# Edge rows split in the first stage, and two of eight attention products moved to ScalarE

**Profiler page.** One profiled execution on the slowest core, in us unless ns is written; L12 is line 12 of the kernel. 1 busy time (PEld: TensorE's weight loads), 2 busy tenths in 40 slices (PEclk: granted clock), 3 DMA queues, 4 the chain that ended last, 5 costly groups with the idle time before them and its releaser, 6 DMA issues. The chain is left out here.

```text
span 4094.5 us, 58911 instructions
## 1 busy us (share of the span) xinstructions
PE 2771.4 (68%) x15438; PEld 1532.6 (37%) x15496; DVE 2726.9 (67%) x4526; ACT 990.8 (24%) x1853; POOL 2795.4 (68%) x2826
## 2 busy tenths in 40 slices
PE   0026307884598889989998357777777777776773
PEld 0016306773355555555555123333333333332321
DVE  3449502331366665666666289999999999999994
ACT  0415203320122222222222012222222222222220
POOL 2169863443777777777777478888888887777762
PEclk9999998775689998999989678888888888888886
DMA  1011231002566666666666111111111111111110
GB/s 48 17 42 64 93 123 52 13 8 29 125 169 171 163 168 168 165 166 171 168 161 171 40 26 23 23 23 23 23 25 23 23 23 22 22 22 23 21 26 2
DMA packets 182644, 293.25 MB, mean 72 GB/s; under 512 B 85533, under 2 KB 117006, under 8 KB 182431
## 3 DMA queue, kind: packets, MB, share of 16 engines
q0 software_dynamic: 102368, 248.55, 25.1%
q1 hardware_dynamic: 80168, 43.98, 3.9%
q10 hardware_dynamic: 54, 0.00, 0.0%
HBM read 256.72 MB, written 36.44 MB: 72 GB/s over the span
## 5 line engine op out<-in xcount | busy, mean ns | idle before, releaser
L1661 POOL DMA_INDIRECT att_hs<-h_table,att_ids x896 | 1138.7, 1271 | 273.1 <-issue 266.4
L1312 POOL DMA_INDIRECT shf_rows<-sheaf_table,shf_ids x896 | 911.3, 1017 | 298.8 <-issue 287.6
L1702 PE MATMUL att_sum_ps<-att_e,all_const 128*128 x1808 | 973.9, 689 | 137.4 <-DVE att_sum_ps L1838 137.4
L1361 PE MATMUL shf_sum_ps<-shf_rows,shf_spread_msg 128*128 x1792 | 742.3, 551 | 2.8 <-DVE shf_spread_msg L1500 2.8
L1702 PEld LDWEIGHTS att_sum_ps<-att_e,all_const 128*128 128x128 f32 x1808 | 389.8, 222 | 637.5 <-issue 621.5
L1856 DVE TENSOR_TENSOR att_e<-att_w_ps,att_hs 128x1024 f32 x448 | 525.5, 1214 | 37.0 <-issue 37.0
L1768 ACT ACTIVATE att_e<-att_e x224 | 248.2, 1155 | 985.5 <-DVE att_e L1878 985.5
L1694 PE MATMUL att_w_ps<-att_w,att_ea_t 128*128 128x512 bf16 x839 | 258.5, 408 | 293.2 <-DVE att_e L1856 288.5
L1361 PEld LDWEIGHTS shf_sum_ps<-shf_rows,shf_spread_msg 128*128 128x128 f32 x1792 | 339.0, 205 | 225.5 <-issue 78.1
L1479 DVE TENSOR_TENSOR shf_prod<-shf_v_sb,shf_own 128x256 f32 x112 | 48.0, 428 | 375.7 <-ACT shf_squares L1448 375.7
L1878 DVE TENSOR_TENSOR att_e<-att_e x112 | 286.5, 2558 | 3.9
(11 more groups left out here) (337 smaller groups left out, 3737.0 us busy)
## 6 DMA issues: line engine op xcount, KB each, us to landing
ea_parts<-adj_ea_parts SPq DMA_DIRECT2D x98, 256.0 KB
shf_rows<-sheaf_table,shf_ids POOLq DMA_INDIRECT x896
att_hs<-h_table,att_ids POOLq DMA_INDIRECT x896, 2.4
adj_ea<-in_edge_attr SPq DMA_DIRECT2D x98, 64.0 KB, 1.9
sheaf_table<-n_hot SPq DMA_DIRECT2D x25, 204.0 KB, 1.9
chunk_lists<-off_no_lists SPq DMA_DIRECT2D x2, 972.0 KB
shf_flat<-chunk_lists POOLq DMA_DIRECT2D x2, 972.0 KB, 5.6
att_flat<-chunk_lists POOLq DMA_DIRECT2D x2, 972.0 KB, 5.2
```

The lines of the kernel that those rows point to most:

```text
L1312: pool.indirect_dma_start(rows[:, q, e, :], None, g.table_d[:], bass.IndirectOffsetOnAxis(ids[:, q, e:e + 1], 0)).then_inc(gathered[q % 2] ...
L1361: mm = pe.matmul(sum_ps[:, 0:C_NODE - C_IOTA], spread_msg[:, b, t].rearrange("p l d -> p (l d)"), rows[:, bass.ds(k % SETS, 1), t, 2 * D + ...
L1661: pool.indirect_dma_start(hs[:, q, e, :], None, g.h_d[:], bass.IndirectOffsetOnAxis(ids[:, q, e:e + 1], 0)).then_inc(gathered[q % 2], 16)
L1702: mm = pe.matmul(sum_ps[:], g.const[:, C_EYE:C_EYE + P], slots(k + 3, r, r + 1).rearrange("p r i a j -> p (r i a j)"), start=False, stop=F ...
```

**Timings so far.**

| what | value |
| --- | --- |
| time, median of 3 runs | 4093.93 us (4089.07 to 4096.86) |
| the profiled execution | 4096.15 us, span 4094.5 us |
| busy: TensorE, VectorE, ScalarE, GpSimd | 68%, 67%, 24%, 68% |
| attention stage, 2420 to 4000 us: VectorE, GpSimd, TensorE, ScalarE busy | 1478.88, 1226.06, 1180.36, 378.04 of 1580 us |
| 500 to 600 us: GpSimd busy; VectorE, TensorE, ScalarE | 68.47 us; 0 |
| one-hot work, waits of the adjacency stage: first instruction of VectorE behind it | waited 149.6 us |

**Computes.**

```python
def _L3_gnn_ref(feat, efeat, W_msg, b_msg, W_attn, b_attn, src, dst):
    w_m = (efeat @ W_msg + b_msg).reshape(E, in_f, -1)     # E x 16 x 16
    w_a = (efeat @ W_attn + b_attn).reshape(E, in_f, -1)
    h_src = feat[src][:, :, None]
    e1 = w_m * h_src
    e2 = w_a * h_src
    seg_max = jax.ops.segment_max(e2, dst, num_segments=N)
    ex = jnp.exp(e2 - seg_max[dst])
    denom = jax.ops.segment_sum(ex, dst, num_segments=N)
    attn = ex / denom[dst]
    ft = jax.ops.segment_sum(e1 * attn, dst, num_segments=N)
    return ft.sum(axis=1)
...
h = jnp.maximum(_layernorm(x, axis=-1), 0.0)
x = x + _L3_gnn_ref(h, edge_attr_16, ..., src, dst)
```

**Patch.** The split of the edge rows moves from the adjacency stage (GpSimd) to the offsets stage (ScalarE and VectorE), in 11 pieces over a ring of 8 buffers; a row is stored with 80 columns, not 128. In the attention stage the part of 128 rows that the weights need is made by two overlapping transposes of 64 columns per slot. Slots 6 and 7 of a chunk get a PSUM pair of their own, and ScalarE multiplies them by h in 32 activations of 32 elements; VectorE keeps three pairs. The lists and h rows in the attention stage are kept for 4 chunks, not 8. The bias of the sheaf layer becomes one bf16 matmul with three rows.

```diff
 def stage_offsets(nc, g, ins):
...
             def _(sp):
                 sp.dma_start(lasts_i[:], ...).then_inc(lasts_in, 16)
+                for j in range(EA_PIECES):
+                    sp.dma_start(g.ea[:, j], edges_of(ins["edge_attr_16"], j)).then_inc(ea_in[j], 16)
...
+            @block.scalar
+            def _(act):
+                def high(j):
+                    rows, parts = split_of(j)
+                    act.wait_ge(ea_in[j], 16)
+                    act.activation(parts[..., 0:2 * D]..., rows..., ACT.Copy).then_inc(ea_high, 1)
+                def middle(j):
+                    act.wait_ge(ea_rest, j + 1)
+                    act.activation(parts[..., 2 * D:3 * D], rows, ACT.Copy).then_inc(ea_mid, 1)
...
+                act.wait_ge(ones_set, 4)
+                high(EA_PIECES)
+                for j in range(EA_RING):
+                    high(j)
+                for j in range(EA_PIECES):
+                    middle(j)
+                    if j:
+                        store(j - 1)
+                    if j and j - 1 + EA_RING < EA_PIECES:
+                        act.wait_ge(g.ea_out, 16 * j)
+                        high(j - 1 + EA_RING)
...
                 c.step(dve.tensor_copy(block_at[:], below[:]))
+                def rest(j):
+                    dve.wait_ge(ea_high, j + 2 if j < EA_PIECES else 1)
+                    dve.tensor_tensor(rows, rows, parts[..., 0:D], ALU.subtract).then_inc(ea_rest, 1)
+                def low(j):
+                    dve.wait_ge(ea_mid, j + 1)
+                    dve.tensor_tensor(parts[..., 4 * D:5 * D], rows, parts[..., 2 * D:3 * D], ALU.subtract).then_inc(ea_low, 1)
+                rest(0)
+                for j in range(EA_PIECES):
+                    rest(j + 1)
+                    low(j)
+                low(EA_PIECES)
                 dve.wait_ge(windows_in, 16 * TILES)
...
 def stage_order(nc, g):
...
+                act.wait_ge(g.ea_out, 16 * (EA_PIECES + 1))
...
 def stage_adjacency(nc, g, ins):
...
-                def split_piece(piece, turn, b, fixed):
...
-                    pool.tensor_copy(now[:, :, 0:3 * D]..., ea[b][:]...).then_inc(split, 1)
-                    pool.wait_ge(split, at(done + 1))
-                    pool.tensor_tensor(ea_rest[:], ea[b][:], now[:, :, 0:D], ALU.subtract).then_inc(split, 1)
-                    pool.wait_ge(split, at(done + 2))
-                    pool.tensor_copy(now[:, :, 3 * D:5 * D]..., ea_rest[:]...).then_inc(split, 1)
-                    pool.wait_ge(split, at(done + 3))
-                    pool.tensor_tensor(now[:, :, 5 * D:6 * D], ea_rest[:], now[:, :, 3 * D:4 * D], ALU.subtract).then_inc(split, 1)
...
 def stage_sheaf(nc, g, ins):
...
-                    pe.matmul(v, ones[:], b2[:].rearrange("o a t d -> o (a t d)"), start=True, stop=False, skip_group_check=True)
+                    pe.matmul(v, ones[BIAS_AT:BIAS_AT + 3], b2_bf[BIAS_AT:BIAS_AT + 3], start=True, stop=False,
+                              skip_group_check=True)
...
 def stage_attention(nc, g, ins, out):
...
+        wa_ps = s.ps("wa_ps", [P, 2, 2 * C2])
...
             def _(pe):
                 def turn(k, b):
...
+                    pe.transpose(t_ps[:, 0, :], ea[:, b].rearrange("p c k -> p (c k)")[:, 0:P], g.eye_bf[:])
                     for r in range(CHUNK):
-                        mm = pe.transpose(t_ps[:, r, :], ea[:, b, r, :], g.eye_bf[:])
+                        for half in range(2):
+                            mm = pe.transpose(t_ps[half * 4 * D:(half + 1) * 4 * D, r, :], ea[:, b, r, half * D:(half + 4) * D],
+                                              g.eye_bf[:])
                     mm.then_inc(turned, 1)
...
+                def weigh_act(k, b):
+                    pe.wait_ge(ea_t_ready, k + 2)
+                    pe.wait_ge(wa_used, k + 1)
+                    for r in range(2):
+                        mm = pe.matmul(wa_ps[:, r, :], ea_t[:, b % 2, 2 * PAIRS_DVE + r, :], w6[:], start=True, stop=True)
+                    mm.then_inc(wa_done, 1)
...
                         for b in range(4):
-                            weigh(k + b, b % 2, (2, 3))
+                            weigh(k + b, b, 2)
                             add(k + b, 0)
-                            weigh(k + (b + 1), (b + 1) % 2, (0, 1))
+                            weigh_act(k + (b + 1), b + 1)
+                            weigh(k + (b + 1), b + 1, 0)
                             add(k + b, 1)
+                            weigh(k + (b + 1), b + 1, 1)
                             turn(k + (b + 2), (b + 2) % 4)
...
+                def weigh_rows(k, b):
+                    act.wait_ge(wa_done, k + 1)
+                    act.wait_ge(sums_done, k + 1)
+                    for r in range(2):
+                        for i in range(D):
+                            mul = act.activation(e12[:, b % 4, 2 * PAIRS_DVE + r, i].rearrange("p a j -> p (a j)"),
+                                                 wa_ps[:, r, i * 2 * D:(i + 1) * 2 * D], ACT.Copy,
+                                                 scale=hs[:, b % EA_SETS, 2 * PAIRS_DVE + r, i:i + 1])
+                    mul.then_inc(wa_used, 1)
...
-                    with act.Fori(0, sets * SETS - 3) as at:
-                        k = act.snap(k_reg)
-                        copy(k + 1)
-                        mask(k + 3, at + 3)
-                        exps(k)
-                        act.reg_add(k_reg, k_reg, 1)
+                    with act.Fori(0, sets * (SETS // 4) - 1):
+                        k, at = act.snap(k_reg), act.snap(at_reg)
+                        for b in range(4):
+                            copy(k + (b + 1), b + 1)
+                            weigh_rows(k + (b + 1), b + 1)
+                            mask(k + (b + 3), b + 3, at + (b + 3))
+                            exps(k + b, b)
...
             def _(dve):
...
                     pair(0)
                     pair(1)
                     products(k, 0)
                     rescale(k)
                     pair(2)
-                    pair(3)
                     products(k, 1)
...
+                    dve.wait_ge(wa_used, k + 2)
```

More of the change, by code:

```diff
@@ L71, in constants @@
     c[:, C_NODE:C_NODE + TILES] = np.arange(TILES)[None, :] * P + np.arange(P)[:, None]
-    part = [0] * 16 + [1] * 16 + [2] * 16 + [0] * 16 + [1] * 16 + [0] * 16 + [0, 1, 2, 0]
+    part = [0] * 16 + [1] * 16 + [0] * 16 + [0, 1, 2, 0] + [0] * 12 + [2] * 16 + [1] * 16 + [0, 1, 2] + [0] * 13 + [0] * 16
     for row, which in enumerate(part):
@@ L137, in spread @@
     return ap.broadcast_to(shape)
+EA_WIDE, EA_ONES = 5 * D, 3 * D
+EA_PIECES, EA_RING = 11, 8
+EA_EACH = E // P
+EA_PIECE = EA_EACH // EA_PIECES
+EA_TAIL = E - P * EA_EACH
+assert EA_PIECE * EA_PIECES == EA_EACH
 def stage_pad(nc, g, ins):
@@ L204, in stage_offsets, with split_of, edges_of @@
         spare_row = s.sb("spare_row", [1, D])
+        ea_in = [s.sem(f"ea_in{j}") for j in range(EA_PIECES + 1)]
+        ones_set, ea_high, ea_rest, ea_mid, ea_low = map(s.sem, ("ones_set", "ea_high", "ea_rest", "ea_mid", "ea_low"))
+        def split_of(j):
+            if j == EA_PIECES:
+                return g.ea_tail[:], g.tail_parts[0:EA_TAIL]
+            return g.ea[:, j], g.ea_parts[:, j % EA_RING]
+        def edges_of(rows, j):
+            whole = rows[0:P * EA_EACH, :].rearrange("(p c) d -> p c d", p=P)
+            return whole[:, j * EA_PIECE:(j + 1) * EA_PIECE, :]
         with nc.Block() as block:
@@ L235, in _ @@
                 pool.memset(spare_row[:], 1.0).then_inc(blank_set, 1)
+                pool.memset(g.tail_parts[:], 0.0).then_inc(ones_set, 1)
+                pool.memset(g.ea_parts[:, :, :, EA_ONES:EA_ONES + D], 0.0).then_inc(ones_set, 1)
+                pool.wait_ge(ones_set, 2)
+                pool.memset(g.tail_parts[0:EA_TAIL, EA_ONES:EA_ONES + 3], 1.0).then_inc(ones_set, 1)
+                pool.memset(g.ea_parts[:, :, :, EA_ONES:EA_ONES + 3], 1.0).then_inc(ones_set, 1)
                 pool.wait_ge(dve_n, SET + LASTS + 2 + TILES + 1)
@@ L240, in _, with store @@
                 pool.wait_ge(windows_in, 16 * TILES)
+            @block.scalar
[3 more added lines that the diff above has]
+                    act.wait_ge(ea_in[j], 16)
+                    act.activation(parts[..., 0:2 * D].rearrange("p c (a d) -> p c a d", a=2) if j < EA_PIECES else
+                                   parts[:, 0:2 * D].rearrange("p (a d) -> p a d", a=2),
+                                   rows.unsqueeze(2).broadcast_to([P, EA_PIECE, 2, D]) if j < EA_PIECES else
+                                   rows.unsqueeze(1).broadcast_to([EA_TAIL, 2, D]), ACT.Copy).then_inc(ea_high, 1)
+                def middle(j):
+                    rows, parts = split_of(j)
+                    act.wait_ge(ea_rest, j + 1)
+                    act.activation(parts[..., 2 * D:3 * D], rows, ACT.Copy).then_inc(ea_mid, 1)
+                def store(j):
+                    act.wait_ge(ea_low, j + 1)
```

(128 more changed lines are left out.)

81 lines of the change are left out of this document (25 added, 56 removed).

**Forecast.** The prediction took GpSimd's split to end the adjacency stage and a 13.3 us loop through the engines to hold attention about equal. It summed 4094 - 147 + 35 + 8 to 3990 us, range 3900 to 4100 us.

**Outcome.** New time over old: 1.0127, so slower.

The changed kernel takes 4145.97 us (median of 4 runs, 4142.78 to 4152.28) against 4092.53 us in the same comparison: ratio 1.0127, interval 1.0113 to 1.0141. It is slower by 53 us, a small amount but clear of the spread of the runs, where 3990 us and faster were forecast. Its profiled span is 4150.6 us, 56.1 us more than the 4094.5 us of before.

| from, to | before, us | after, us | difference |
| --- | --- | --- | --- |
| start to the first matmul of layers 0 and 1 | 635.1 | 474.5 | -160.6 |
| to the first gather of the sheaf layer | 415.9 | 420.0 | +4.1 |
| to VectorE's first product with h in attention | 1334.7 | 1313.8 | -20.9 |
| to the end | 1708.8 | 1942.3 | +233.5 |

What follows compares the result with a forecast made beforehand.

Steps and rivals of the forecast that it cites:

- this loop: Attention stage: exponentials, rescaling, additions, matmuls and rows close a loop of 13.3 us against a plain step of about 13.1 us.
- the cost of a row: Attention stage, ScalarE: one 32-element activation estimated at 0.11 us, so 3.6 us for 32 rows.
- The other terms of the loop: Attention stage, besides the rows: 6.0 us from rescaling to matmuls, 0.6 us mask and lists, 3.1 us exponentials to rescaling's end.
- From rescaling to the rows' start: Attention stage: from rescaling's end to the end of the first two of the next matmuls, 6.0 us.
- from the exponentials to the end of rescaling: Attention stage: 3.1 us remain of 3.8 us.
- mask and lists: Attention stage: they take 0.6 us of the loop.
- The strongest way to slower: Attention stage: 0.2 us per row, loop 16.1 us, kernel about 4240 us; chance 0.13 for slower in all.
- The split on GpSimd: Adjacency stage: the split of edge rows runs on alone until 606.8 us; taking it out saves some 147 us.
- the new split: First stage, ScalarE and VectorE: loading 6.4 MB and storing 16 MB costs 35 us, an estimate without a row.
- The sheaf stage, left at zero: Sheaf stage: the cheaper bias was counted as no gain.
- the 131 us: Attention stage, VectorE: one product of 1.17 us less per chunk over 112 chunks, a gain not expected to show.

**Why the prediction was wrong.**

**Main cause of the slower kernel.** The order of TensorE's program closed a loop through four engines in the attention stage: exponentials, VectorE's products and rescaling, the first half of TensorE's additions, its matmuls for slots 6 and 7, ScalarE's 32 rows, the next exponentials. A turn of it took 16.11 us in the step read from the trace, where a like step of the kernel before took 13.95 us; the plain steps, 13.0 us before, took 15.1 to 16.7 us. With these two matmuls put ahead of the additions, and nothing else altered, the kernel took 3891.77 us in place of 4145.97 us, and the rows, still 5.79 us, were off the path. With the order of the changed kernel kept and the rows made two wide activations of 1.26 us, it took 3956.83 us in one run, so the rows' time did lie in the loop.

**The loop was foreseen, its size was not.** The prediction named this loop and put it at 13.3 us, about a plain step of before, so the stage was to lose 8 us; it lost 233.5 us. (By its own terms it would have been 17 us, 0.2 us on each of 87 plain steps; that slip is small beside the miss.) The step of the prediction that failed is the cost of a row, one activation of 32 elements. From one 128-element activation whose successor started 0.17 us later, 0.11 us was estimated for 32 elements, 3.6 us for 32 rows. The 32 rows took 5.79 us, 0.181 us each. A figure for the start of another instruction behind one activation was read as a rate, and scaled down with the size. It does not shrink like that: with the rows made two activations of 512 elements, these took 1.26 us, 0.63 us each. A straight line through 0.63 us and 0.181 us, which is an estimate, has a fixed part of 0.15 us per instruction. The page "ScalarE: Activation LUTs" of the Trainium skill, in its section "What ACT_TABLE_LOAD costs", gives 186 ns plus 0.833 ns per element, 93 ns more for a pointer operand, and 93 ns of overlap between neighbours: by that an estimate of 213 ns per row, 6.8 us for 32. The trace, at 0.181 us, lies below that, but nearer to it than to the 0.11 us.

**The other terms of the loop.** From rescaling to the rows' start 6.0 us were put down, and it was 6.96 us; from the exponentials to the end of rescaling 3.43 us in place of 3.1 us; mask and lists, put at 0.6 us, hide behind the rows' end, so that the next exponentials are recorded from 0.07 us before that end. The four differences, the rows first, are +2.2, +1.0, +0.3 and -0.7 us, together 2.8 us, and 2.2 us of it are the rows. Of the +1.0 us, 0.8 us is the first half of the additions: its eight passes took 6.19 us behind a wait of 4.04 us for rescaling, where they took 5.36 us behind a wait of 1.40 us in the step of before. TensorE's granted clock was 0.50 in the first 3 us behind the wait of 4.04 us, and 1.00 in the second half, whose eight passes took 3.60 us. Its mean granted clock from 2400 to 3700 us was 0.80, a mean between its two levels (1.2 and 2.4 GHz are 0.5 and 1), where it was 0.85 before and 0.86 with the matmuls first (busy us and counts of each engine, then the clock, as in the view of a window):

```profile
2400.00:3700.00 1300.00, 973.55 (x2802) 410.48 (x2846) 1217.17 (x1217) 313.56 (x445) 1034.05 (x814) 0.85 0.13 23
...
2400.00:3700.00 1300.00, 926.31 (x3131) 396.69 (x3168) 989.49 (x988) 701.96 (x2858) 854.73 (x696) 0.80 0.09 14
```

The first line is the kernel before, the second the changed one: TensorE, its weight loads, VectorE, ScalarE, GpSimd. All but ScalarE, which got the rows, are busy for less of the same time.

**The strongest way to slower was the one that came.** The prediction had said that 0.2 us per row would make the loop 16.1 us and the kernel 4240 us. The loop was 16.1 us, at 0.181 us per row and with the other terms above. The time stayed below 4240 us mainly since the stages ahead gained 177.4 us and not 112 us. The loop's length came out at the named 16.1 us in part by luck, from a cheaper row and dearer other terms. The condition was given too low a chance, 0.13 for every way to slower: two rows of other instructions could not exclude it.

**The early stages.** The split on GpSimd ran 147 us beyond the one-hot work, and 35 us were put down for the new split, a net gain of 112 us. The layers start 160.6 us earlier. The 35 us, an estimate without a row, were too much: the new split delays the adjacency stage's gathers by only 8.7 us (the first one starts at 229.2 us before and at 237.9 us after), and without GpSimd's split beside it VectorE made the smaller one-hot in 360 ns in place of 583 ns, 104 times, 23 us in all. The sheaf stage, left at zero, gave 20.9 us.

**Why little of the work taken from VectorE comes back even with the loop open.** VectorE loses one product of 1.17 us in each of 112 chunks, 131 us. But before the change GpSimd's gathers of h start from 2352.7 to 3960.0 us, 14.4 us per chunk, and they waited for almost nothing but their own issue (266.4 of 273.1 us). The view of the line (least, median, longest ns, first and last start) and the page's line (busy us, mean ns, idle us before them, releaser):

```profile
L1661 POOL DMA_INDIRECT att_hs<-h_table,att_ids x896: 940/947/2942, 2352.7 to 3960.0; - x180
...
L1661 POOL DMA_INDIRECT att_hs<-h_table,att_ids x896 | 1138.7, 1271 | 273.1 <-issue 266.4
```

With the matmuls for slots 6 and 7 put first they take 14.4 us per chunk. A second loop remained in that run, for the change had also put the matmuls for slots 2 and 3 behind the second half of the additions; with these put ahead too, the gathers take 14.2 us per chunk, the kernel 3876.84 us, and the attention stage 1669.8 us, 39 us below the 1708.8 us of before. With only the matmuls for slots 2 and 3 put ahead, 4143.48 us, the first loop held the time where the change had it. VectorE had looked like the limit, at 1479 of 1580 us busy; GpSimd stood just behind it, and a busy share that leaves out the gap of 0.30 us between two gathers hid this. That GpSimd sets the pace of the fastest kernel is read from its unbroken gathers and the chain; no run made the gathers shorter to show it. The prediction expected none of the 131 us either, but for the loop's sake alone; GpSimd does not occur in its account of the stage.

**What to carry to other kernels.**

When work moves to another engine, follow one turn of the dependences through the programs' orders, and place each new producer as early as its inputs allow: moving two matmuls ahead of eight passes was worth 254 us here. Price many small instructions by the spacing of the same instruction in a row, and where no row shows it, let the range hold the fixed cost undiminished. Before counting on work taken from the busiest engine, add its issue gaps to the busy time of the second busiest: here 39 us of 131 us came back in the fastest run.

**What the runs showed of the hardware.**

A GpSimd gather takes 0.94 us, and up to 2.95 us when it is issued while a VectorE instruction with two inputs in SBUF is under way. The timeline of the fastest run, 3876.84 us, which puts the matmuls for slots 6 and 7 and those for slots 2 and 3 each ahead of a half of the additions (start us, duration us):

```profile
3001.72 2.35 DVE L1919 TENSOR_TENSOR att_e<-att_w_ps,att_hs  x2
...
3002.93 0.94 POOL L1688 DMA_INDIRECT att_hs<-h_table,att_ids  x1 [0.30 <-issue]
...
3011.15 2.56 DVE L1941 TENSOR_TENSOR att_e<-att_e  x1
...
3011.69 2.83 POOL L1688 DMA_INDIRECT att_hs<-h_table,att_ids  x1 [0.30 <-issue]
```

The gather issued during the subtraction (L1941), both of whose inputs lie in SBUF, ends 0.81 us after it; the one issued during the products (L1919), which read PSUM and SBUF, takes its 0.94 us. From 2500 to 3600 us every gather issued during such a subtraction ended 0.81 to 0.83 us behind it. Those issued during a reciprocal, with its one input in SBUF, took 0.94 to 0.96 us. So a shorter step does not shorten the gathers: their mean was 1231 ns in the changed kernel and 1300 ns in the fastest run. The page "SBUF — State Buffer" of the Trainium skill, in "Who interferes with whom", says that a VectorE instruction with two SBUF inputs contends with a GpSimd instruction that reads SBUF. The gather takes its list of rows from SBUF, and this trace agrees, with 2.83 us against 0.94 us.

In the changed kernel 32 rows of 32 elements on ScalarE take 5.79 us, 0.181 us each, while the profile gives each a mean duration of 0.401 us: the recorded durations overlap, and only the span of the group is its cost.
